# Wide attention: keys and queries through ScalarE's ring of banks, split from an SBUF copy

### What does this kernel compute?

```python
# layer 0: keys and values from x (rotated) and from the context ("latents"), queries from the context
xn, ln = layer_norm(x, gamma_x, beta_x), layer_norm(latents, gamma_l, beta_l)
q = ln @ Wq * 64 ** -0.5
k = concat([rope_rotate_k(xn @ Wk), ln @ Wk], axis=tokens)     # 1024 keys
v = concat([xn @ Wv, ln @ Wv], axis=tokens)
out = softmax(q @ k.T) @ v
x = x + tanh(g[0]) * (out @ Wo)
# layer 1: 512 keys from the context, queries from layernorm(x), no rotation
out = softmax((x @ Wq) @ (context @ Wk).T * 64 ** -0.5) @ (context @ Wv)
x = x + tanh(g[1]) * (out @ Wo + bo)
```

### Which lines change?

The keys are made in two separate fills (`kc`: the rotated half, `kl`: the others), and these and the queries go through ring A. ScalarE copies the fill whole into SBUF (`ROT`, `KF`, `QF`), which frees the bank (for `kc` the four copies into `SW` come before it is freed), and makes the rounded parts from the SBUF copy. VectorE rotates (`kr`) and subtracts (`kcl`, `kll`, `ql`) from SBUF, at named places of the list. The maxima are placed one to a place in layer 0. The output projection is made in two fills of half the rows, at the last place of one step and the second place of the next. The reciprocal of the sums is written into `AT` itself. The core of the diff:

```diff
+    if KC == 8:
+        ahead, maxima = 3, {1: [3], 2: [4], 3: [5], 4: [6], 5: [7]}
+        made = {0: ["kc"], 1: ["q"], 2: ["kr", "kl"], 3: ["ql", "kch"], 4: ["kll"], 5: ["kcl"]}
+        first_maxima = {6: [0], 7: [1, 2]}
+        at_sum, at_row, at_out = 4, 6, ((0, 7), (1, 1))
+    else:
+        ahead, maxima = 2, {1: [2], 2: [3]}
+        made = {0: ["kl"], 1: ["q", "kll"], 2: ["ql"]}
+        first_maxima = {3: [0, 1]}
+        at_sum, at_row, at_out = 2, 3, ((0, 3), (1, 1))
...
     def fills_a(step):
...
-        return [step] if step[0] in ("mr", "v") else []
+        return [step] if step[0] in ("mr", "v", "kc", "kl", "q") else []
     def fills_d(step):
-        return [step] if step[0] in ("xT", "cT", "k", "q", "mx", "sm", "out") else []
+        return [step] if step[0] in ("xT", "cT", "mx", "sm", "out") else []
...
# TensorE
-                    Dv.wait_room(pe, step)
+                    A.wait_room(pe, step)
...
-                        for h in range(KH):
-                            last = by_rows(Dv.slot(step)[:, h, :], (wkh, wkl) if split else wk, cols, h == 1)
-                    last.then_inc(Dv.filled, 1)
+                        w = (wkh, wkl) if split else wk
+                    by_rows(A.slot(step)[:, :], w, cols, kind == "q" or (own_keys and kind == "kl")).then_inc(A.filled, 1)
...
-                        Dv.wait_emptied(pe, ("q", n))
+                        pe.wait_ge(s_kp, n + 1)
+                        pe.wait_ge(s_ql, n + 1)
...
-                    for t in range(T):
+                    for t in range(2 * i, 2 * i + 2):
...
# ScalarE
+                elif kind == "kc":
+                    n = step[1]
+                    A.wait_filled(act, step)
+                    if n:
+                        act.wait_ge(s_kc, n)
+                    nc.scalar.copy(ROT[:, :], A.slot(step)[:, :])
+                    for q in range(4):
+                        ins = nc.scalar.copy(SW[32 * q:32 * q + 32, :], A.slot(step)[32 * (q ^ 1):32 * (q ^ 1) + 32, :])
+                    ins.then_inc(A.emptied, 1)
...
+                elif kind == "kl":
+                    n = step[1]
+                    A.wait_filled(act, step)
+                    if n:
+                        act.wait_ge(s_kl, n)
+                    nc.scalar.copy(KF[:, :], A.slot(step)[:, :]).then_inc(A.emptied, 1)
+                    A.wait_emptied(act, step)
+                    for e in range(2):
+                        for r in range(2):
+                            ins = nc.scalar.copy(KHI[HALF * r:HALF * r + HALF, n % SLOTS, e, KS - S:KS],
+                                                 KF[HALF * e:HALF * e + HALF, :])
+                    ins.then_inc(s_kp, 1)
                 elif kind == "q":
...
+                    nc.scalar.copy(QF[:, :], A.slot(step)[:, :]).then_inc(A.emptied, 1)
+                    A.wait_emptied(act, step)
                     for e in range(2):
                         rows = slice(HALF * e, HALF * e + HALF)
-                        nc.scalar.copy(QA[rows, n % SLOTS, e, :], Dv.slot(step)[rows, 0, :])
-                        ins = nc.scalar.copy(QB[rows, n % SLOTS, e, :], Dv.slot(step)[rows, 0, :])
+                        nc.scalar.copy(QA[rows, n % SLOTS, e, :], QF[rows, :])
+                        ins = nc.scalar.copy(QB[rows, n % SLOTS, e, :], QF[rows, :])
...
# VectorE
-                    ch.step(nc.vector.tensor_tensor(ROT[:, :], Dv.slot(("k", n))[:, 0, :], cos[:, :], ALU.mult))
+                    ch.step(nc.vector.tensor_tensor(ROT[:, :], ROT[:, :], cos[:, :], ALU.mult))
...
-                        ins = nc.vector.tensor_tensor(QA[other, n % SLOTS, e, :], Dv.slot(("q", n))[rows, 0, :],
+                        ins = nc.vector.tensor_tensor(QA[other, n % SLOTS, e, :], QF[rows, :],
...
-                    nc.vector.reciprocal(R[:, :], Dv.slot(step)[:, 0, :]).then_inc(Dv.emptied, 1)
+                    nc.vector.reciprocal(AT[:, n % NS, :], Dv.slot(step)[:, 0, :]).then_inc(Dv.emptied, 1)
...
-                    nc.vector.scalar_tensor_tensor(row, Dv.slot(step)[:, :, :].rearrange("p a n -> p (a n)"),
-                                                   g.tg[:, gate:gate + 1], row, ALU.mult, ALU.add).then_inc(Dv.emptied, 1)
+                    nc.vector.scalar_tensor_tensor(row, Dv.slot(step)[:, 0, :], g.tg[:, gate:gate + 1], row, ALU.mult, ALU.add).then_inc(Dv.emptied, 1)
```

More of the change, by code:

```diff
@@ L185, in put @@
         at.setdefault((step + place // KC, place % KC), []).extend(items)
-    def produce(m):
-        ks = [("k", m)], ([("kr", m)] if rope else []) + [("kl", m)], [("kc", m)] if rope else []
-        return ks, [("q", m)], [("ql", m)]
     def norm(b):
         return [("ln", b, i) for i in range(x_pieces + c_pieces)]
-    ahead = F // 2 - (F == 8)
+    if KC == 8:
[8 more added lines that the diff above has]
+        at_sum, at_row, at_out = 2, 3, ((0, 3), (1, 1))
@@ L195, in wide_order @@
     opening = norm(0) + [("xT", 0), ("cT", 0)]
     for m in range(2):
-        (k, kl, kc), q, ql = produce(m)
-        opening += k + kl + q + ql + kc
+        opening += [(kind, m) for p in range(KC) for kind in made.get(p, [])]
     opening += [("v", 0, kc) for kc in range(KC)]
     opening += [("mx", 0, f) for f in range(F)] + [("mr", 0)] + [("mx", 1, f) for f in range(ahead)]
-    for n in range(N + 1):
+    for n in range(N):
         b, s = n // NS, n % NS
[L203 to L258, removed]
@@ new lines, in wide_order @@
+        for p in range(KC):
+            if p >= 2:
+                put(n, p, ("pv", n, p - 2))
+                if s == NS - 1 and b + 1 < B:
+                    put(n, p, ("v", b + 1, p - 2))
+            elif n:
+                put(n, p, ("pv", n - 1, KC - 2 + p))
+                if s == 0:
+                    put(n, p, ("v", b, KC - 2 + p))
+                if p == 1:
+                    put(n, p, ("oc", n - 1))
+            if n + 2 < N:
+                put(n, p, *[(kind, n + 2) for kind in made.get(p, [])])
+            if n + 1 < N:
+                put(n, p, *[("mx", n + 1, f) for f in maxima.get(p, [])])
+            if n and p == at_sum:
+                put(n, p, ("sm", n - 1))
+            if n and p == at_row:
+                put(n, p, ("at", n - 1))
+            if n + 1 < N and p == at_row:
+                put(n, p, ("mr", n + 1))
+            if n + 2 < N:
+                put(n, p, *[("mx", n + 2, f) for f in first_maxima.get(p, [])])
@@ new lines, in wide_order @@
+        if n and s == 0:
+            for i, (step, p) in enumerate(at_out):
+                put(n + step, p, ("out", b - 1, i))
+        if s == 0 and b + 1 < B:
+            first = NS * b - NS // 2 if b else 0
+            end = (NS * b + 2) * KC - 3
+            items = norm(b + 1)
+            for i, item in enumerate(items):
+                put(0, first * KC + 1 + i * (end - first * KC - 1) // len(items), item)
+            put(NS * b + 1, KC - 2, ("xT", b + 1), ("cT", b + 1))
+    for kc in (KC - 2, KC - 1):
+        put(N, 0, ("pv", N - 1, kc))
@@ L259, in wide_order @@
+    put(N, 0, ("oc", N - 1), ("sm", N - 1), ("at", N - 1), ("out", B - 1, 0), ("out", B - 1, 1))
     steps = opening
@@ L291, in fills_a @@
             return [("st", step[1], 2 * step[2] + e) for e in range(2)]
-        return [step] if step[0] in ("mr", "v") else []
+        return [step] if step[0] in ("mr", "v", "kc", "kl", "q") else []
     def fills_d(step):
-        return [step] if step[0] in ("xT", "cT", "k", "q", "mx", "sm", "out") else []
-    emptying = [{"kl": ("k",) + s[1:], "ql": ("q",) + s[1:]}.get(s[0], s) for s in order
-                if s[0] in ("xT", "cT", "kl", "ql", "mx", "sm", "out")]
-    assert emptying == [f for s in order for f in fills_d(s)]
+        return [step] if step[0] in ("xT", "cT", "mx", "sm", "out") else []
     with ExitStack() as ctx:
@@ L319, in wide_attention_stage @@
             ROT, SW = sb("ROT", [P, S]), sb("SW", [P, S])
+        KF, QF = sb("KF", [P, S]), sb("QF", [P, S])
         ones = sb("ones", [P, HALF])
@@ L327, in wide_attention_stage @@
         SU = sb("SU", [P, 2, 2, S])
-        OS, R = sb("OS", [P, S]), sb("R", [P, S])
+        OS = sb("OS", [P, S])
         AT = sb("AT", [P, OC, S])
@@ L345, in wide_attention_stage @@
         s_xn, s_cl, s_cols = sem("xn"), sem("ctxnorm"), sem("columns")
-        s_sw, s_rot, s_kh, s_kp, s_qh = sem("swapped"), sem("rotated"), sem("ctx_keys_hi"), sem("keys_hi"), sem("queries_hi")
-        s_kc, s_nm = sem("ctx_keys_lo"), sem("negmax")
+        s_rot, s_kh, s_kp, s_qh = sem("rotated"), sem("ctx_keys_hi"), sem("keys_hi"), sem("queries_hi")
+        s_kc, s_kl, s_ql, s_nm = sem("ctx_keys_lo"), sem("keys_lo"), sem("queries_lo"), sem("negmax")
         s_pv, s_su, s_os, s_at, s_ob = sem("pv"), sem("expsum"), sem("osum"), sem("attnT"), sem("out_bias")
@@ L450, in _ @@
                     columns(step, CN)
-                elif kind in ("k", "q"):
+                elif kind in ("kc", "kl", "q"):
                     n = step[1]
```

(94 more changed lines are left out.)

### What does the profiler show before the change?

How to read it: one execution, slowest core, us unless ns; L and a number is a source line. 1 busy time by engine, 2 the same in 40 slices (tenths; PEclk the granted TensorE clock), 3 DMA queues, 4 the chain that set the end, 5 groups by cost and what they waited for, 6 DMA issues and landing times. The chain is left out here.

```text
span 6388.4 us, 70513 instructions
## 1 busy us (share of the span) xinstructions
PE 5446.6 (85%) x25520; PEld 3249.6 (51%) x25520; DVE 4201.2 (66%) x7564; ACT 2481.5 (39%) x4246; POOL 1350.3 (21%) x799
## 2 busy tenths in 40 slices
PE   5888888888788868886888779999699969999798
PEld 2433334433444436664677534343388843333687
DVE  5666666554666668786777755555476766666787
ACT  3455544542555531111122134445444425545222
POOL 1443344440333322221222300000000022222000
PEclk8999999999999989897999879999899979999899
DMA  1000000000000000003000042323100023332000
GB/s 50 4 4 4 4 4 4 1 5 5 20 7 7 4 14 1 1 1 119 1 1 1 20 73 40 70 47 60 45 1 1 1 47 73 73 70 37 26 1 27
DMA packets 121232, 155.02 MB, mean 24 GB/s; under 512 B 18739, under 2 KB 75509, under 8 KB 120629
## 3 DMA queue, kind: packets, MB, share of 16 engines
q1 hardware_dynamic: 120886, 150.51, 10.7%
HBM read 112.72 MB, written 37.75 MB: 24 GB/s over the span
## 5 line engine op out<-in xcount | busy, mean ns | idle before, releaser
L416 POOL TENSOR_TENSOR l0x_SU<-l0x_SU,l0x_PT 128x1024 f32<-128x1024 f32 x192 | 462.7, 2410 | 340.7 <-ACT l0x_PT L632 339.6
L1423 DVE TENSOR_REDUCE l2x_negm<-l2x_d 128x2 bf16<-128x1024 f32 x256 | 315.0, 1231 | 251.0 <-PE l2x_d L1178 244.3
L1423 DVE TENSOR_REDUCE l3x_negm<-l3x_d 128x2 bf16<-128x1024 f32 x256 | 311.5, 1228 | 156.1 <-PE l3x_d L1175 152.1
L632 ACT ACTIVATE l0x_PT<-l0x_a 128x512 f32<-128x512 f32 x512 | 279.8, 595 | 343.4 <-PE l0x_a L522 340.5
L799 DVE TENSOR_REDUCE l0x_mpart<-l0x_d 128x2 f32<-128x1024 f32 x256 | 305.8, 1217 | 144.9 <-PE l0x_d L492 140.9
L1291 ACT ACTIVATE l2x_PT<-l2x_a 128x512 f32<-128x512 f32 x512 | 278.0, 595 | 299.9 <-PE l2x_a L1206 299.2
L1291 ACT ACTIVATE l3x_PT<-l3x_a 128x512 f32<-128x512 f32 x512 | 278.0, 595 | 225.1 <-PE l3x_a L1206 225.0
L2650 PE MATMUL l1c_d<-l1f_XS,l1c_CT 128*128 128x256 f32 x1024 | 258.3, 403 | 59.1 <-DVEq L2157 40.6
L533 PE MATMUL l0x_o<-l0x_PT,l0x_V 128*64 128x512 f32 x1024 | 298.6, 663 | 8.3 <-ACT l0x_OS L638 8.3
L521 PE MATMUL l0x_a<-l0x_QA,l0x_KHI 128*128 128x512 f32 x512 | 243.3, 475 | 63.8 <-ACT l0x_PT L632 63.8
L2296 ACT ACTIVATE l1a_LC<-l1a_LC 128x512 f32<-128x512 f32 x134 | 84.6, 632 | 519.2 <-DVEq L2239 519.2
(11 more groups left out here) (561 smaller groups left out, 14073.7 us busy)
## 6 DMA issues: line engine op xcount, KB each, us to landing
l1b_EW<-in_L_expert_w SPq DMA_DIRECT2D x16, 1024.0 KB, 9.3
l2x_scr<-l2x_KN SPq DMA_DIRECT2D x16, 1024.0 KB, 4.3
l3x_scr<-l3x_KN SPq DMA_DIRECT2D x16, 1024.0 KB, 4.3
l2x_KD<-l2x_scr SPq DMA_DIRECT2D x96, 128.0 KB, 6.6
l2x_QD<-l2x_scr SPq DMA_DIRECT2D x96, 128.0 KB, 9.3
l3x_KD<-l3x_scr SPq DMA_DIRECT2D x96, 128.0 KB, 5.8
l3x_QD<-l3x_scr SPq DMA_DIRECT2D x96, 128.0 KB, 8.7
X<-in_x SPq DMA_DIRECT2D x1, 4096.0 KB, 14.2
```

The lines of the kernel that those rows point to most:

```text
L416: nc.gpsimd.tensor_tensor(total, so_far, PT[:, i % NPAIR, :, :], ALU.add).then_inc(s_su, 1)
L632: nc.scalar.activation(PT[:, i % NPAIR, e, :], A.slot(fill)[:, :], ACT.Exp).then_inc(A.emptied, 1)
L1423: nc.vector.tensor_reduce(dst[:, 2 * h:2 * h + 2, 0], out[:, :, :], AX.X, ALU.max, negate=True)\
```

### How long did it take before?

| | |
|---|---|
| median of 3 runs | 6403.27 us (6400.0 to 6415.85) |
| the profiled execution | 6390.22 us, span 6388.4 us |
| busy shares of the span | PE 85%, PEld 51%, DVE 66%, ACT 39%, POOL 21% |
| steps of layer 0's attention | scores from about 80 to 1400 us of the span |
| steps of layer 1's attention | scores from about 1620 to 2340 us of the span |

### Faster or slower?

Change in run time: +1.3%.

| | before | after |
|---|---|---|
| median | 6408.38 us (6400.0 to 6415.85) | 6490.58 us (6485.47 to 6492.96) |
| ratio | | 1.0128, 95% interval 1.011 to 1.0145 |
| the profiled execution, its span | 6390.22 us, 6388.4 us | 6492.96 us, 6491.2 us |
| layer 0: first to last start of an exponential | 1280.9 us | 1347.7 us |
| layer 1: the same | 678.4 us | 701.1 us |

The change makes the kernel 82 us slower by the medians. The two profiles are 102.8 us apart in span: 66.8 us of that lies in layer 0's attention and 22.7 us in layer 1's. The rest, some 13 us, lies behind layer 1's attention, in stages that the change does not touch: from the last exponential of layer 1 to the end it is 4071 us in the profile of before and 4086 us in that of after, and 4078 to 4091 us in those of the experiments.

What follows compares the result with a forecast made beforehand. The prediction took both wide attentions to be held by hand-overs, not by any engine's sum. It summed 42 + 50 + 30 - 12 = 110 us off 6403, predicting 6290 us, 8 in 10 between 6190 and 6385.

Steps and rivals of the forecast that it cites:

- VectorE's arithmetic keeps its size: Wide attentions of both layers: the change was taken to leave the amount of VectorE's arithmetic as it was, with no added cost.
- The waits that were to vanish: TensorE's waits in both wide attentions for key and query releases and for exponentials, counted as 42, 50 and 30 us won.
- the queries' release: First wide attention: TensorE's 36.1 us wait over about 27 of 32 steps goes, 42 us for all.
- the keys' and queries' release: Second wide attention: TensorE's waits of 30.3 and 17.4 us go, about 50 us for all steps.
- the wait for exponentials: TensorE's 53.1 us wait, queued behind ScalarE's ten to twelve copies per step; half of it taken as won, 30 us.
- The copies, charged 10 to 15 us: ScalarE's added whole copies, three per step in the first stage, two in the second: 94 us of work, mostly hidden.
- The other side that was named: Scores' ring stalls behind ScalarE's copies: nearly all 94 us in line, a third of 92 won, about 6465 us; slower 0.12.

### Why was the prediction wrong?

The forecast was 6290 us, 110 us faster; measured were 6490.58 us against 6408.38, 82 us slower (ratio 1.0128, 1.011 to 1.0145).

**The main cause** is where the change puts VectorE's work: in layer 0 the row maxima, for which TensorE waits, come later. Two things make them late, and taking away either one removes the whole loss of 82 us; one of them is the place of a single subtraction, worth 93 us.

The first is a place. The rotated keys' subtraction now stands between the reciprocal of the sums and the last row maximum. Moving that one subtraction one place later, behind the maximum, brought the kernel from 6490.58 to 6397.08 us, 93 us (from 1.0128 to 0.9984 of the kernel before).

The second are holds. In their new places VectorE's operations with two SBUF inputs meet GpSimd's additions of the exponentials, and stand still while one of about 2.35 us runs. With these additions cut short in both kernels, the changed one took 6301.15 us and the one before 6313.05: the 82 us of loss were gone, and the 12 us of lead are within the noise.

The two are not one effect. Moving the subtraction cut TensorE's wait for the finished maxima from 65.1 to 24.2 us in 1100 and left its wait ahead of the sums at 55.7 us; short additions cut the latter to 1.9 us and left 52.5 us for the finished maxima. In the changed kernel the moved subtraction's two halves took 3.0 us a step, of which 1.4 us are its undisturbed length and the rest is hold. So the 93 us are the hold's only in part; whether the two cures add up was not run.

**The step that failed** was "VectorE's arithmetic keeps its size", together with what the sum leaves out: nothing in it asks what the new list puts ahead of the row maxima. Four operations of layer 0 (the subtractions of the rotated keys, the queries and the other keys, and the product with the sines) went from 916, 688, 688 and 681 ns to 1506, 1138, 932 and 1697 ns; the sines' product and the rotated keys' subtraction by a new place alone, the other two by a new place and an operand in SBUF in place of PSUM. In the 25 steps of layer 0 between 200 and 1300 us that is (0.590 x 50 + 0.450 x 50 + 0.244 x 50 + 1.016 x 26) / 25, about 3.6 us a step; the step itself grew by about 2.15 us. The trace of before held a warning: the one subtraction that already read two SBUF tiles had a mean of 916 ns where those with an operand in PSUM had 688. The Trainium skill says in "SBUF — State Buffer", under "Who interferes with whom", that VectorE with two SBUF inputs and a GpSimd instruction that reads SBUF exclude each other, and that the one that issues later waits for the other to finish. The trace agrees: the subtraction that started 0.10 us behind an addition of 2.34 us ended about 2.1 us late, and the subtractions with an operand in PSUM (681 to 695 ns in all 128 cases of the kernel before) were never held.

**The waits that were to vanish did vanish.** In the first stage TensorE no longer waits 36.1 us for the queries' release, and 5.9 instead of 53.1 us for exponentials; the second stage's 30.3 and 17.4 us for the keys' and queries' release are gone. But the forecast counted them as won (of the wait for exponentials only half; the copies that these queued behind, ten to twelve a step by the forecast, are sixteen in the trace of before). They were given back as new waits for VectorE: 65.1 us for the finished maxima (37.8 before), 55.7 us ahead of the sums and 23.1 us ahead of the transposes in layer 0, 42.5 us behind the reciprocal in layer 1. Even with GpSimd's additions short the change was worth 12 us and not 110, and the new list itself left TensorE waiting 52.5 us for the finished maxima (14.3 us in the kernel before with the same cut). By that comparison 94 of the 192 us between forecast and result go with the holds, and 98 us with waits counted as won and given back and with copies priced too low; how these two share them was not measured.

**The copies, charged 10 to 15 us.** Added to the kernel before, in its places and read by nothing, they cost 86.5 us (6496.91 us against 6410.45, ratio 1.0139), nearly their whole 94 us of busy time, although ScalarE was idle for half of the stage. They stand ahead of the next exponentials, for which TensorE then waited 82.3 instead of 53.1 us in 1100. In the new list TensorE waited only 5.9 us for exponentials; what the copies cost there was not measured.

**Layer 1** lost 22.7 us. Its subtractions rose from 688 to 848 and 910 ns, which is 2 x 0.160 + 2 x 0.222 = 0.76 us a step or 24 us in 32 steps; with GpSimd's additions cut short in both kernels its extent was 676.4 us against 675.2 us. So there the holds account for the loss within 2 us.

**The other side that was named**, the scores' ring stalling behind ScalarE's copies, gave about the right time (6465 us) for the wrong reason, which is luck: waits of TensorE for a copy in that ring are 15.4 + 6.6 us of 1100.

**Idle time costs twice.** Of the 3.1 us by which a layer-0 step is longer than in the kernel with the one subtraction moved (43.5 against 40.4 us), TensorE's idle time is 2.0 us (187.3 and 147.3 us idle in 1100 us, over 25.3 and 27.2 steps); the other 1.1 us are busier matmuls at a lower granted clock (0.90 against 0.94 in these stretches). The windows view of the changed kernel shows the falls, each right after one of the long waits. Its columns are the stretch, its length, the busy time of PE, PEld, DVE, ACT and POOL, and then the granted clock, the third from the end:

```profile
650.00:656.00 6.00, 5.75 (x12) 1.78 (x12) 5.66 (x12) 1.19 (x2) 2.39 (x2) 0.50 0.00 0
...
663.60:669.00 5.40, 5.32 (x19) 2.49 (x19) 2.85 (x9) 2.34 (x4) 1.16 (x1) 0.50 0.00 0
```

After the wait of 3.02 us that ends at 650.25 us and after the one of 4.95 us that ends at 663.68 us TensorE works at 0.50, its lower level of 1.2 GHz.

**What stays open:** whether moving the subtraction and cutting the additions short would add up, how the 93 us divide between the subtraction's own length and its hold, what the copies cost in the new list, and how the 91 us that the kernel before gains from short additions divide between its own holds and earlier sums.

### What carries over to other kernels?

Before you move an operand from PSUM to SBUF, or an operation with two SBUF inputs to another place, look at what GpSimd does at that moment: here such operations went from about 690 ns to means of up to 1697 ns. And look at what comes next in VectorE's list, since that sets the price, held or not. Put such operations where GpSimd has a gap, or behind the result that another engine is waiting for. A wait that a change removes is won only if no other engine's result ends just behind it, so read the second-latest arrival at the same point before adding up.

### What did the hardware show that was not expected?

- One subtraction (3.0 us for its two halves on average, 1.41 us undisturbed), moved by one place in a list that runs 32 times, was worth 93 us (1.4%) of the kernel: about 3 us a step, 2.0 of them TensorE's idle time and the rest matmuls at a lower clock.
- Small operations are held as well: in the kernel before, the layer norm's 128x4 products in layer 0 averaged 409 and 522 ns (L62, L63), single ones up to 2.2 and 2.3 us, and the means fell to 166 and 161 ns when GpSimd's additions were short.
- For VectorE the source made little difference when nothing was in its way: 688 ns from PSUM, 686 ns from SBUF for 64x512. ScalarE's rounding copies of the same size took 580 ns from PSUM and 617 ns from SBUF.
